# A second, column-major copy of x, an earlier weighing step, and two reorderings in a fused depooling and mixture-of-experts kernel

## What was changed

An array `x_cols`, x with features as rows and tokens as columns, is made on the host and loaded straight into `x_t`, ahead of `x_sb`; the transposes of x on TensorE and the two copies of them on ScalarE go. On TensorE the order becomes decays of both halves, projections of both halves, then the depooled products. On VectorE `copy_tokt(0)` moves ahead of the reductions that make the slots. PLAIN goes from 11 to 9; `weigh_slots` moves from tile 8 to tile 7, `sum_parts` from tile 9 to tile 8, `late_slots` from tile 7 to tile 9; and `weigh_plain` begins behind the copy of tile 8 instead of tile 11.

```diff
-PLAIN = 11
+PLAIN = 9
@@
             for h in range(HALVES):
+                sp.dma_start(x_t[:, cols(h)], x_cols[:, cols(h)]).then_inc(xt_in[h], 16)
+            for h in range(HALVES):
                 sp.dma_start(x_sb[:, seqs(h), :], xv[:, seqs(h), :]).then_inc(x_in[h], 16)
@@ ScalarE
-            def copy_xt(h):
-                act.wait_ge(xt_ps, h + 1)
-                nc.scalar.activation(x_t[:, cols(h)], ps_x[h][:], ACT.Copy).then_inc(xt_ready, 1)
             squares(0)
             squares(1)
-            copy_xt(0)
             scale_mix(0)
-            copy_xt(1)
             scale_mix(1)
...
                 copy_y(j)
-                if PLAIN <= j < PLAIN + (PLAIN + 1) // 2:
-                    for i in range(2 * (j - PLAIN), min(2 * (j - PLAIN) + 2, PLAIN)):
+                if PLAIN - 1 <= j < PLAIN - 1 + (PLAIN + 1) // 2:
+                    for i in range(2 * (j - PLAIN + 1), min(2 * (j - PLAIN + 1) + 2, PLAIN)):
                         weigh_plain(i)
@@ VectorE
                 place[:].rearrange("p (a b) e -> p a (b e)", a=1).to_broadcast([P, TOP, B * E]), ALU.mult))
+            copy_tokt(0)
...
             at = step(nc.vector.tensor_scalar(slot_tile[:], slot[:], 7, None, ALU.arith_shift_right))
-            copy_tokt(0)
...
-                if j == 7:
+                if j == 8:
+                    sum_parts()
+                if j == 9:
                     late_slots()
-                if j == 9:
-                    sum_parts()
@@ TensorE
-            def turn_x(h):
-                pe.wait_ge(x_in[h], 16)
-                transpose_half(x_sb, ps_x[h], h, xt_ps)
             def project(h):
-                pe.wait_ge(xt_ready, h + 1)
+                pe.wait_ge(xt_in[h], 16)
...
-            turn_x(0)
             mix_decays(0)
             mix_decays(1)
-            turn_x(1)
             project(0)
             project(1)
...
-                if j == 8:
+                if j == 7:
                     weigh_slots()
@@ host
+        "x_cols": xs.transpose(2, 0, 1).reshape(D, T),
```

More of the change, by code:

```diff
@@ L53, with build @@
 C_DESC, C_STEP, C_TILE, C_COL, C_CODE, C_BASE, C_SKIP, C_ROW, C_ALL = 0, 8, 15, 38, 166, 182, 190, 198, 199
-def build(nc, x_rows, ctx_rows, mask_t, params, decays, consts, bias, w_gate_up, w_down, out):
+def build(nc, x_rows, x_cols, ctx_rows, mask_t, params, decays, consts, bias, w_gate_up, w_down, out):
     with ExitStack() as stack:
@@ L231, in build @@
         rstd_ready = sem("rstd_ready")
-        xt_ps = sem("xt_ps")
-        xt_ready = sem("xt_ready")
+        xt_in = [sem(f"xt_in{h}") for h in range(HALVES)]
         proj_ps = sem("proj_ps")
```

## The computation

```python
def _L0_xattn_ref(embeds, patch_embeds, patch_lens, W_in, b_in, g_res, g_init):
    h = rmsnorm(embeds, g_res)
    h = jnp.einsum('bld,ed->ble', h, W_in) + b_in
    h_patch = rmsnorm(patch_embeds, g_init)
    return _hnet_depool(h, h_patch, patch_lens)     # decayed running sum of patches, picked per token, plus h

def _L0_ffn_ref(x, Wr, Wg, Wu, Wd):                 # xt: [1024, 128], E = 8, K = 2, DFF = 512
    logits = jnp.einsum('td,ed->te', xt, Wr)
    scores = jax.nn.softmax(logits, axis=-1)
    k_scores, k_ids = jax.lax.top_k(scores, K)
    k_w = k_scores / (k_scores.sum(axis=-1, keepdims=True) + eps)
    combine = jnp.sum(jax.nn.one_hot(k_ids, E, dtype=x.dtype) * k_w[..., None], axis=1)
    h = jax.nn.relu(jnp.einsum('td,efd->etf', xt, Wg)) * jnp.einsum('td,efd->etf', xt, Wu)
    out_e = jnp.einsum('etf,edf->etd', h, Wd)
    return jnp.einsum('te,etd->td', combine, out_e)

x = x + _L0_xattn_ref(_layernorm(x, axis=-1), ctx_2048, ...)
x = x + _L0_ffn_ref(_layernorm(x, axis=-1), ...)
```

## Baseline

| | |
|---|---|
| time, median of 3 runs | 111.48 us (110.4 to 111.69) |
| the profiled execution: its own time, its span | 111.59 us, 109.9 us |
| busy: PE, DVE, ACT, POOL | 85%, 52%, 40%, 54% |
| granted TensorE clock, mean | 0.986 |
| memory traffic in the first five slices of 2.75 us | 73, 268, 342, 92, 280 GB/s |
| VectorE's first statistics of x begin at | 9.91 us |
| costliest line of the chain of work that ended last | POOL y_d L427, 13% |

### One profiled run, no edit

The page is one execution under the profiler, slowest core; times in us unless marked ns, Lnnn a source line. Parts: engine busy times, 40 slices in busy tenths (PEclk is TensorE's granted clock), DMA queues, the critical chain, the costliest instruction groups (busy, mean ns, idle before and its releaser), DMA issues.

```text
span 109.9 us, 2560 instructions
## 1 busy us (share of the span) xinstructions
PE 93.6 (85%) x844; PEld 88.5 (81%) x844; DVE 57.5 (52%) x175; ACT 43.4 (40%) x125; POOL 59.2 (54%) x74
## 2 busy tenths in 40 slices
PE   0559999988699699999999999999999999969230
PEld 0438897656698499999998999999999999969120
DVE  5668679889974133575663235553333333430681
ACT  3277813069972023333332333555554333421100
POOL 7559900491515777777777200177766777760010
PEclk9999999999999999999999999999999999999995
DMA  3885799806151718799999788666766610016405
GB/s 73 268 342 92 280 419 419 328 0 147 71 186 18 248 55 269 210 380 296 327 328 261 206 106 276 215 222 221 275 240 226 222 54 26 28 38 233 155 0 191
DMA packets 7941, 21.84 MB, mean 199 GB/s; under 512 B 1542, under 2 KB 2442, under 8 KB 7801
## 3 DMA queue, kind: packets, MB, share of 16 engines
q1 hardware_dynamic: 6009, 18.72, 48.0%
q0 software_dynamic: 1344, 2.50, 10.8%
q10 hardware_dynamic: 576, 0.46, 1.3%
HBM read 18.53 MB, written 3.41 MB: 200 GB/s over the span
## 4 chain that ended last, share of the span: by engine, by line
PE 45%; issue 13%; POOL 13%; DVE 13%; DMA 10%; ACT 1%; POOLq 1%; SPq 0%; DVEq 0%; ACTq 0%
POOL y_d L427 13%; PE ps_g L1000 10%; PE ps_u L1009 10%; PE ps_out L1025 8%; DMA y_back<-y_d 5%; DMA tok<-tok_d,get_at 3%; PE ps_g L896 3%; DMA y_d<-y_sb,put_at 2%; PE ps_x L935 2%; PE ps_x L863 2%; PE ps_x L983 2%; PE ps_x L919 2%; PE ps_out L987 1%; DVE pick_slot L686 1%; PE ps_u L877 1%
## 5 line engine op out<-in xcount | busy, mean ns | idle before, releaser
L427 POOL DMA_INDIRECT y_d<-y_sb,put_at x20 | 20.1, 1005 | 16.0 <-ACT y_sb L537 10.2
L418 POOL DMA_INDIRECT tok<-tok_d,get_at x21 | 21.4, 1018 | 9.4 <-issue 6.1
L1000 PE MATMUL ps_g<-tok_t,w_ring 128*128 128x128 f32 x184 | 24.6, 277 | 1.5 <-DVE tok_t L672 1.4
L1025 PE MATMUL ps_out<-wd_all,hid_t 128*128 (+1 forms) x184 | 24.5, 276 | 0.7 <-ACT y_sb L519 0.5
L1009 PE MATMUL ps_u<-tok_t,w_ring 128*128 128x128 f32 x184 | 24.3, 275 | 0.0
L1000 PEld LDWEIGHTS ps_g<-tok_t,w_ring 128*128 128x128 f32 x184 | 22.4, 192 | 1.9 <-DVE tok_t L672 1.8
L672 DVE COPY tok_t<-ps_out 128x128 f32<-128x128 f32 x21 | 6.1, 291 | 33.6 <-PE ps_out L987 33.6
L1025 PEld LDWEIGHTS ps_out<-wd_all,hid_t 128*128 128x128 f32 x184 | 22.4, 192 | 1.0 <-DVE hid_t L749 0.6
L1009 PEld LDWEIGHTS ps_u<-tok_t,w_ring 128*128 128x128 f32 x184 | 22.4, 192 | 0.0
L498 ACT ACTIVATE relu_g<-ps_g 128x512 f32<-128x512 f32 x23 | 13.7, 596 | 13.6 <-PE ps_g L1000 13.5
L749 DVE TENSOR_TENSOR hid_t<-relu_g,ps_u 128x512 f32<-128x512 f32 x23 | 15.6, 678 | 2.9 <-PE ps_u L1009 2.9
(11 more groups left out here) (153 smaller groups left out, 122.7 us busy)
## 6 DMA issues: line engine op xcount, KB each, us to landing
w_ring<-w_gate_up SPq DMA_DIRECT2D x23, 512.0 KB, 6.0
wd_all<-w_down SPq DMA_DIRECT2D x1, 2048.0 KB, 7.8
ctx_sb<-ctx_rows SPq DMA_DIRECT2D x2, 512.0 KB, 5.0
y_d<-zeros SPq DMA_DIRECT2D x4, 256.0 KB, 5.7
y_back<-y_d SPq DMA_DIRECT2D x2, 512.0 KB, 4.5
x_sb<-x_rows SPq DMA_DIRECT2D x2, 256.0 KB, 5.8
tok_d<-xr SPq DMA_DIRECT2D x2, 256.0 KB, 3.0
tok<-tok_d,get_at POOLq DMA_INDIRECT x21, 5.8
```

The costliest lines, as they stand in the source:

```text
L418: nc.gpsimd.indirect_dma_start(out=tok[:, j, :], out_offset=None, in_=tok_d, in_offset=bass.IndirectOffsetOnAxis(ap=get_at[:, j:j + 1], ax ...
L427: nc.gpsimd.indirect_dma_start(out=y_d, out_offset=bass.IndirectOffsetOnAxis(ap=put_at[:, j:j + 1], axis=0), in_=y_sb[:, j, :], in_offset= ...
L1000: last = nc.tensor.matmul(ps_g[j % 2][:, c * P:(c + 1) * P], w_ring[:, j % RING, c * P:(c + 1) * P], tok_t[:, j % 3, :], start=True, stop= ...
L1025: last = nc.tensor.matmul(ps_out[1][:, 0:D], hid_t[:, j % 2, c * P:(c + 1) * P], wd[:, c * D:(c + 1) * D], start=(c == 0), stop=(c == FC - 1))
```

## Expected

It took the projection at the start, TensorE and the scatters in the tiles, then TensorE's tail as bounds; 1.2 + 0.2 + 3.1 = 4.5 us, from 111.48 to 107.0 us, range 105.8 to 108.7.

## Measured

Run time went down by 4.3%.

The changed kernel takes 106.46 us (median of 5 runs, 105.83 to 108.08) against 111.48 us; the ratio is 0.9565, 95% interval 0.9485 to 0.9646. The span of the profiled execution goes from 109.9 to 104.6 us.

A forecast was written before the change was run, and what follows sets the result against it.

The forecast's parts named there:

- the backlog of scatters: GpSimd's scatters in the tiles: weighed from tile 8 on, the last starts near 92.4 instead of 96.37 us, 3.9 us sooner.
- the point of catching up: Scatters at 1.34 us each against tiles at 2.79 us: started near 62 us, they catch up about tile 16.
- TensorE's tail: End: late products to 102.19 us, sixteen more take 1.0 us; last sums near 103.0 instead of 106.13 us, 3.1 us gained.
- The start: VectorE's sums, without transposes and their copies, start near 13.1 instead of 14.40 us; x1 comes about 1.2 us earlier.
- GpSimd's rstd: Next bound at the start: GpSimd's pair, 12.01 to 13.99 us, first half there at about 13.0, second at 14.0.
- A late x_sb: Likeliest shortfall, at the start: x_sb, behind an extra 512 KB costing 1.5 us, comes late and eats the first 1.2 us.
- The earlier copy of the first tile: Start: copying the first tile earlier, against slots 0.3 us later, may give another 0.2 us.
- The rival: Start: idle TensorE's clock falls by half, roughly 7 us of work doubles, to about 114 us; slower at 0.03.

The follow-up runs named there:

- the shorter start alone: The changed kernel with the weighing put back to where it was (PLAIN 11); column copy of x and earlier copy_tokt(0) stay: ratio 0.9859, median 110.98 us.

## Afterwards

### Why the prediction was right

**The main cause: the backlog of scatters.** The prediction said that GpSimd's 20 scatters, which ran back to back from 70.91 us on, set the end, and that an earlier weighing would let them catch up with the tiles. That is what happened. With the earlier weighing alone, on the unchanged start, the kernel took 106.86 us against 111.5 us, ratio 0.9597 (0.9532 to 0.9662); the whole change has 0.9565 (0.9485 to 0.9646). With everything but the earlier weighing the ratio was 0.9859, and by the medians of all runs (110.98 against 111.5 us) it gained only 0.5 us. In the three traces with the late weighing, the last four sums of VectorE start 14.1 to 14.5 us behind the copy of tile 19, the last tile that is scattered, in the two with the early one 10.3 and 10.5 us: about 4 us, by this step.

**The pace and the point of catching up.** The prediction had 1.34 us per scatter against 2.79 us per tile, and the catch-up at about tile 16. In the changed kernel the last three scatters, those of tiles 17 to 19, each waited about 1.8 us for their tile. With the changed kernel's weighing begun two tiles later (first scatter at 66.59 instead of 61.37 us), the last scatter lost only 0.56 us against its tile. So the first scatter's start is not handed on in full: the backlog passes on only what GpSimd cannot work off before the last tile. That kernel's time was 108.06 us against 106.46 all the same; of these 1.6 us the trace shows 0.56 at the scatter, and the rest is not explained. The predicted delay behind the tile was a bit too short: the last scatter was foreseen 0.73 us after the start of the copy of tile 19 and came 1.14 us after it, since GpSimd needs 0.77 us from the end of the copy to the scatter.

**The mis-sized term: TensorE's tail.** The prediction let only 3.1 of 3.9 us reach the end (its own terms, 102.19 + 1.0, give 103.2 and not 103.0 us, so 2.9). It took the late products, the matmuls that add the last three tiles, as fixed up to 102.19 us, and made TensorE's tail the new bound. The pair of traces shows 4.18 us from tile 19 to the last sums: 3.56 us at the last scatter (4.70 us behind the start of its tile's copy before, 1.14 now), all of which reached the end, and 0.62 us behind it. The late products were not fixed; they hung on the backlog by two paths, as these rows of the kernel before show:

```profile
95.25 0.31 ACT L530 ACTIVATE y_part<-y_rest 128x128 bf16<-128x128 f32 x1 [0.42 <-DVE y_rest L803]
...
97.36 0.46 POOL L435 TENSOR_TENSOR y_part<-y_rest,y_part 128x128 bf16<-128x128 f32 x1
...
102.06 0.69 DVE L841 TENSOR_TENSOR x_h<-y_back,x 128x512 f32<-128x512 f32 x1 [4.17 <-DMA y_back<-y_d]
...
103.52 0.35 DVE L803 SCALAR_TENSOR_TENSOR y_rest<-ps_out,slot_weight,y_part 128x128 f32<-128x128 f32 x1
...
104.26 1.12 PE L1053 MATMUL ps_x<-y_part,slot_token 128*128 128x128 bf16 x16 [2.07 <-ACT y_part L530]
...
104.68 0.69 DVE L841 TENSOR_TENSOR x_h<-y_back,x 128x512 f32<-128x512 f32 x1 [0.81 <-DMA y_back<-y_d]
```

The first batch had waited for a small subtraction on GpSimd, whose input was ready at 95.56 us (95.25 + 0.31) but which stood behind the last scatter and began at 97.36. The last sixteen waited for `y_rest`, which VectorE makes only behind its first sums with `y_back`, at 103.52 us; in the changed kernel that is 99.00. With the subtraction moved to VectorE in the old kernel, TensorE's first late products and its last down product came 1.03 us earlier relative to the tiles, and the time stayed (ratio 1.0013, 0.9947 to 1.0078), since `y_back` set the end there. The earlier scatters freed both, so the tail moved with them. In the changed kernel the last sums follow a chain of VectorE that runs without a gap behind `y_back` (97.55 to 100.87 us), with TensorE's late products ending at nearly the same time, 100.98. Of the 0.62 us behind the scatter it is not shown that the change made them: VectorE's wait of 0.81 us for the second half of `y_back` (row at 104.68) has no counterpart of that size in the other two traces with the late weighing, and the stretch from the last scatter's start to the last sums varies from trace to trace: 9.41 to 9.83 us with the late weighing, 9.14 and 9.31 with the early one, 9.86 with the weighing begun two tiles later.

That GpSimd holds to its order agrees with the Trainium skill, TensorE: Matmul & The Clock Gate, whose table of specifications, at its head, calls the queues of ScalarE, VectorE and GpSimd strict first-in first-out. The trace agrees: 1.80 us from ready input (95.56) to start (97.36), while the last two scatters, ahead of it in the queue, were at work.

**The start.** The prediction put 1.2 us on the removed transposes and their copies. TensorE's pace in the projections differs from trace to trace (see the last part), so like has to be compared with like. Measured from the begin of the statistics of x to the add that makes x1, the two traces in which TensorE became fast earliest show 5.94 us with transposes (10.15 to 16.09) and 5.20 without (10.16 to 15.36); the pair of before and after, slow for most of the projections in both, shows 6.66 and 5.78. So it is 0.7 to 0.9 us by these two pairs. The bound named next, GpSimd's rstd (the scale of the normalisation), showed on the new start only where TensorE was fast, with a wait of 0.26 us; in the changed kernel's trace the sums still waited for the projection, up to 13.61 us instead of the foreseen 13.1. A late x_sb, the shortfall that it feared, did not show: the statistics began as soon as VectorE was done with its picks, at 10.19 us, without waiting.

**The earlier copy of the first tile.** It was put at 0.2 us and is worth 0.48 us. From the start of VectorE's operation that makes `place_k`, ahead of the slots, to GpSimd's first gather it is 6.61 us (27.15 to 33.76 before) in all three traces with the copy in its old place and 6.13 us (26.57 to 32.70 in the changed kernel) in all three with it moved.

**The rival.** The prediction named, as the strongest way to a slower kernel, that TensorE, idle for want of transposes, would fall to half its clock and double some 7 us of the start. This did not come: the granted clock reads 1.00 from 4 to 20 us in both kernels, and the start got shorter. Nor do the durations show it: the median matmul of the projections took 421, 275 and 276 ns in the three traces with transposes and 417, 276 and 422 ns in the three without.

**The sum.** 1.2 + 0.2 + 3.1 = 4.5 us was predicted, and 0.7 + 0.5 + 4.0 = 5.2 us is what the parts add up to by the traces; the medians differ by 5.0 us. The start's two terms came out near their sum by errors of opposite sign, which was luck, and the term for the tail was undersized. By the times the start's share is not clear of noise: the whole change (106.46 us) is only 0.4 us below the earlier weighing alone (106.86), and the intervals of their ratios overlap.

### What to carry to other kernels

When an in-order queue holds a backlog, look at the last item: is it released by its producer, or is it only next in line? While it is only next in line, work that starts the queue earlier pays at the end, up to the point where it catches up with the producer; here the last three scatters already waited for their tiles, so a still earlier start should add nothing, though no run tried it. And before a second engine's tail is taken as the next bound, look at what it waited for: if that stood behind the same backlog, as GpSimd's subtraction and VectorE's `y_rest` did here, the tail moves too.

### What the runs showed of the hardware

TensorE changed its speed in the middle of the projections, at a point that differs from run to run, while the column of the granted clock shows 1.00 from 4 to 20 us. By-line statistics, durations min/median/max in ns, of the projections' matmuls in the changed kernel, and then in the kernel with the shorter start alone:

```profile
L887 PE MATMUL ps_g<-w_in_c,x_t x16: 273/417/417, 11.6 to 14.6; 128*128 128x128 f32 x16
```

```profile
L887 PE MATMUL ps_g<-w_in_c,x_t x16: 275/276/422, 11.6 to 13.8; 128*128 128x128 f32 x16
```

The pace can be read where one speed holds throughout: by the same view of the projections in the changed kernel with its weighing begun two tiles later, and by a row of the timeline of the changed kernel, a product of a tile with matmuls of the same shape.

```profile
L887 PE MATMUL ps_g<-w_in_c,x_t x16: 374/422/422, 11.2 to 14.4; 128*128 128x128 f32 x16
```

```profile
90.39 1.06 PE L989 MATMUL ps_g<-tok_t,w_ring 128*128 128x128 f32 x8
```

The sixteen of 422 ns start 0.21 us apart ((14.4 - 11.2) / 15); the eight, of 276 ns each, start 0.11 us apart ((1.06 - 0.276) / 7). They overlap, and the pace doubles from one to the other. That is the step between TensorE's two levels, 1.2 and 2.4 GHz, read from the pace, since the granted clock does not show it.

In the first two traces the same sixteen matmuls, begun at the same 11.6 us by the same start of the program, take 3.23 us in one and 2.51 us in the other. TensorE had been busy without a gap since about 9.75 us in both. Most of the 16 run at the lower level in one and at the higher in the other; the rise comes within the projections, early or late by chance. This is 0.7 us of noise, as much as the removed transposes are worth. It accounts for most of why the start's gain, read at the copy of tile 19, was 1.08 us in one trace and 1.64 us in the other: the add that makes x1 begins at 15.97 and 15.36 us. The kernel before was slow for most of its projections too (median 421 ns).

The Trainium skill, TensorE: Matmul & The Clock Gate, Part 1, says that the array starts at 1.2 GHz, doubles under sustained activity, and that the point of the change varies between runs of one kernel. The rows here agree: starts 0.21 and 0.11 us apart for one shape, and medians of 417 and 276 ns for one and the same line.
